# Graph attention with a residual layer norm on eight cores: three edits in the last four microseconds of work and at the last Q eviction

## What was changed

- In the last pass of the loop over units, VectorE takes the maxima of the third quarter, then evicts the last Q, then takes the maxima of the fourth quarter. Before, both maxima came ahead of the eviction.
- Of the four identity product pairs of the last group, that of the first graph stands between the second and the third of the last transposes. The other three stay behind the attention products.
- GpSimd's `shift` is made in one instruction from mean and rstd, of the first graph of each pair alone; `minus_mean` falls away.
- Of the last four graphs, ScalarE makes the results of the first and third and issues their stores itself; VectorE makes those of the second and fourth, and SyncE issues their stores.

```diff
             def store(b):
-                if FINAL <= b < NB - 1:
-                    sp.wait_ge(final_normed, b - FINAL + 1)
-                else:
-                    sp.wait_ge(normed, min(b, FINAL) + 1)
+                sp.wait_ge(normed, b + 1 if b < FINAL else FINAL + (b - FINAL) // 2 + 1)
                 sp.dma_start(out[b], row_cells(b)).then_inc(rows_stored[row_slot(b)], 16)
...
-            for b in range(FINAL, NB):
+            for b in range(FINAL + 1, NB, 2):
                 store(b)
...
             def final_scales(b):
 
-                two = slice(b % GB, b % GB + 2)
+                two, cell = slice(b % GB, b % GB + 2), slice(b % GB, b % GB + 1)
                 pool.wait_ge(mean_ready, b + 2)
                 nc.gpsimd.tensor_tensor(var_eps[:, two], mean_var[:, two, 1], eps[:],
                                         ALU.add).then_inc(var_ready, 2)
-                nc.gpsimd.tensor_scalar(minus_mean[:, two], mean_var[:, two, 0], -1.0, None,
-                                        ALU.mult).then_inc(minus_ready, 1)
                 pool.wait_ge(var_ready, b + 2)
                 nc.gpsimd.tensor_tensor(rstd[:, two], var_eps[:, two], minus_half[:],
                                         ALU.pow).then_inc(rstd_ready, 2)
-                pool.wait_ge(minus_ready, (b - FINAL) // 2 + 1)
                 pool.wait_ge(rstd_ready, b + 2)
-                nc.gpsimd.tensor_tensor(shift[:, two], minus_mean[:, two], rstd[:, two],
-                                        ALU.mult).then_inc(shift_ready, 2)
+                nc.gpsimd.tensor_scalar(shift[:, cell], mean_var[:, b % GB, 0:1], rstd[:, cell], -1.0,
+                                        ALU.mult, ALU.mult).then_inc(shift_ready, 1)
...
-                act.wait_ge(shift_ready, b - FINAL + 1)
+                act.wait_ge(shift_ready, (b - FINAL) // 2 + 1)
                 nc.scalar.activation(row_cells(b), o_bank(b), ACT.Identity, bias=shift[:, cell],
                                      scale=rstd[:, cell]).then_inc(final_normed, 1)
...
-            for b in range(FINAL, NB - 1):
+            for b in range(FINAL, NB, 2):
                 final_result(b)
+                act.wait_ge(final_normed, (b - FINAL) // 2 + 1)
+                act.dma_start(out[b], row_cells(b)).then_inc(rows_stored[row_slot(b)], 16)
...
                 masked_maxima(u, 0)
-                masked_maxima(u, 2)
-                q_out(u + 1)
+                if u < LAST - 1:
+                    masked_maxima(u, 2)
+                    q_out(u + 1)
+                else:
+                    masked_scores(u, 2)
+                    masked_scores(u, 3)
+                    maxima(u, 2)
+                    q_out(u + 1)
+                    maxima(u, 3)
...
-            result(NB - 1)
+            result(FINAL + 1)
+            result(FINAL + 3)
...
-            for i in range(GB):
-                probs_transposed(LAST, i)
+            probs_transposed(LAST, 0)
+            probs_transposed(LAST, 1)
+            add_rows(FINAL)
+            probs_transposed(LAST, 2)
+            probs_transposed(LAST, 3)
             attention_out(LAST, 0)
             attention_out(LAST, 1)
-            for b in range(FINAL, NB):
+            for b in range(FINAL + 1, NB):
                 add_rows(b)
```

More of the change, by code:

```diff
@@ L97, in gnn_attention @@
         shift = sb("shift", [P, GB])
-        minus_mean = sb("minus_mean", [P, GB])
         minus_half = sb("minus_half", [P, 2])
@@ L134, in gnn_attention @@
         rows_hi_ready, rows_lo_ready = sem("rows_hi_ready"), sem("rows_lo_ready")
-        minus_ready, shift_ready, final_normed = sem("minus_ready"), sem("shift_ready"), sem("final_normed")
+        shift_ready, final_normed = sem("shift_ready"), sem("final_normed")
         def w_staged(w, i):
```

## What the kernel has to compute

```python
# x: (128, 128, 512) float32, adj: (128, 128, 128) int32, 16 heads of 32
q, k, v = heads(x @ Wq + bq), heads(x @ Wk + bk), heads(x @ Wv + bv)
scores = einsum('bhqd,bhkd->bhqk', q, k) / sqrt(32)
scores = where(adj[:, None] == 0, -inf, scores)
attn = softmax(scores)
y = merge_heads(einsum('bhqk,bhkd->bhqd', attn, v)) @ Wo + bo
h = x + y
out = (h - mean(h)) / sqrt(var(h) + 1e-5)      # over the last 512
```

## Where the time went without the edit

| | |
|---|---|
| time, median of 3 runs | 266.12 us |
| the profiled execution's own time | 265.35 us |
| its span, first to last instruction, slowest core | 263.5 us |
| spans of the eight cores | 262.3 to 263.5 us |
| granted TensorE clock, mean of a core | 0.991 to 0.995 |
| TensorE busy | 252.3 us (96%) |
| VectorE busy | 206.0 us (78%) |
| ScalarE busy | 177.4 us (67%) |
| GpSimd busy | 61.2 us (23%) |
| chain that ended last: PE, DVE, DMA, SyncE's queue, ACT | 84%, 3%, 3%, 3%, 3% |

### Its profile

How to read it: one execution, slowest core, us unless ns; L and a number is a source line. 1 busy time by engine, 2 the same in 40 slices (tenths; PEclk the granted TensorE clock), 3 DMA queues, 4 the chain that set the end, 5 groups by cost and what they waited for, 6 DMA issues and landing times.

```text
span 263.5 us, 5778 instructions; the slowest of 8 cores (262.3 to 263.5 us)
## 1 busy us (share of the span) xinstructions
PE 252.3 (96%) x2084; PEld 205.8 (78%) x2084; DVE 206.0 (78%) x386; ACT 177.4 (67%) x649; POOL 61.2 (23%) x85
## 2 busy tenths in 40 slices
PE   7899999999999999999999999999999999989990
PEld 7678887887888878888887878888787888877760
DVE  2559999969869697987949598896959899899552
ACT  3658696898578492938759393856839675779523
POOL 1120100048630703013350522009800100201012
PEclk9999999999999999999999999999999999999997
DMA  6999001405130241303040110405200000200104
GB/s 155 280 320 299 25 4 51 110 0 133 30 101 0 59 113 42 92 0 92 0 132 0 44 51 0 133 0 124 79 2 1 13 29 0 82 1 4 40 2 159
DMA packets 11837, 18.48 MB, mean 70 GB/s; under 512 B 1440, under 2 KB 3488, under 8 KB 11808
## 3 DMA queue, kind: packets, MB, share of 16 engines
q1 hardware_dynamic: 11808, 18.10, 23.9%
HBM read 13.90 MB, written 4.19 MB: 69 GB/s over the span
## 4 chain that ended last, share of the span: by engine, by line
PE 84%; DVE 3%; DMA 3%; SPq 3%; ACT 3%; issue 2%; POOL 1%; POOLq 0%; DVEq 0%; ACTq 0%
PE kq_bank L710 29%; PE pT_bank L710 29%; PE pT_bank L786 11%; PE scores L771 6%; PE oy_bank L803 5%; DMA probs<-Wv 3%; PE scores L710 2%; ACT probs L417 1%; SPq L241 1%; SPq L245 1%; DVE probs L564 1%; DVE neg_max L550 1%; SPq L238 1%; PE kq_bank L803 1%; ACT rows L446 1%
## 5 line engine op out<-in xcount | busy, mean ns | idle before, releaser
L417 ACT ACTIVATE probs<-probs,neg_max 128x128 f32<-128x128 f32 x256 | 99.0, 390 | 5.0 <-DVE neg_max L550 5.0
L542 DVE TENSOR_TENSOR probs<-scores,mask_add 128x512 f32<-128x512 f32 x64 | 41.1, 684 | 21.6 <-PE scores L771 11.7
L564 DVE TENSOR_TENSOR probs<-probs,inv_sum 128x512 f32<-128x512 f32 x64 | 47.3, 739 | 2.2
L417 ACT ACTIVATION_READ_ACCUMULATOR probs<-probs,neg_max 128x1 f32 x256 | 48.3, 189 | 0.0
L427 ACT ACTIVATE probsT<-pT_bank 128x512 f32<-128x512 f32 x64 | 34.7, 594 | 17.4 <-PE pT_bank L786 17.3
L550 DVE TENSOR_REDUCE neg_max<-probs 128x4 f32<-128x512 f32 x64 | 40.7, 677 | 0.0
L410 ACT ACTIVATE k_all<-kq_bank,bias_cols 128x512 f32<-128x512 f32 x16 | 10.9, 684 | 44.1 <-PE kq_bank L710 44.1
L786 PE MATMUL pT_bank<-ident,probs 128*128 128x128 f32 x256 | 34.6, 277 | 0.5 <-ACT probsT L427 0.3
L786 PEld LDWEIGHTS pT_bank<-ident,probs 128*128 128x128 f32 x256 | 28.5, 140 | 5.4 <-issue 1.0
L339 POOL TENSOR_TENSOR var_eps<-mean_var,eps 128x1 f32<-128x1 f32 x12 | 2.3, 189 | 118.3 <-DVE mean_var L607 118.3
L710 PE MATMUL kq_bank<-xT_hi,wk_hi 128*128 128x512 f32 x64 | 25.6, 399 | 1.0 <-DVE xT_lo L520 0.9
(11 more groups left out here) (117 smaller groups left out, 438.7 us busy)
## 6 DMA issues: line engine op xcount, KB each, us to landing
rows<-x SPq DMA_DIRECT2D x16, 256.0 KB, 4.0
result<-rows SPq DMA_DIRECT2D x16, 256.0 KB, 2.3
x_raw<-xT SPq DMA_DIRECT2D x8, 256.0 KB, 3.1
probsT<-xT SPq DMA_DIRECT2D x4, 256.0 KB, 6.0
adj_in<-adj SPq DMA_DIRECT2D x16, 64.0 KB, 6.0
probs<-Wv SPq DMA_DIRECT2D x4, 256.0 KB, 8.7
rows<-xT SPq DMA_DIRECT2D x4, 256.0 KB, 8.4
probs<-Wk SPq DMA_DIRECT2D x2, 256.0 KB, 5.1
```

Of the source, the lines that this page charges most:

```text
L417: last = nc.scalar.activation(probs[two][:, h, :], probs[two][:, h, :], ACT.Exp, bias=neg_max[:, two, h:h + 1], accum_out=exp_sum[:, two, ...
L542: nc.vector.tensor_tensor(probs[u % 2][:, heads(i), :], scores[:, :, i * S:(i + 1) * S], mask_add[:, g % 2, i, :].unsqueeze(1).broadcast_t ...
L564: nc.vector.tensor_tensor(probs[two][:, heads(i), :], probs[two][:, heads(i), :], inv_sum[:, two, heads(i)].unsqueeze(2).broadcast_to([P, ...
```

## Measured

Change in run time: -0.42%.

The changed kernel took 264.52 us, the kernel before in the same comparison 265.33 us (medians of 11 runs each). The ratio is 0.9958, with an interval of 0.9940 to 0.9977: faster by 0.42%, or 1.1 us (0.6 to 1.6). The kernel before stood at 266.12 us in its first three runs and at 265.33 us over all eleven; one run of the changed kernel, at 297 us with one die at a lower clock, is left out of the ratio.

A forecast was written before the change was run, and what follows sets the result against it. VectorE's probabilities bound the eviction stretch (0 gained), TensorE the identity pair (0.35 us), results and queued store issues the tail (0.5 us). Together 0.85 us off 266.12 gave 265.3 us, range 264.9 to 265.9.

The forecast's parts named there:

- 0.85 us off 266.12: Whole kernel: 0.35 us and 0.5 us gained, taken off the kernel before's 266.12 us, giving 265.3 us.
- the identity pair: Between the last transposes: 0.46 us of products put in TensorE's idle gap, later transposes delayed about 0.1; 0.35 us gained.
- the tail: Last results and stores: shorter GpSimd scale chains, results split over ScalarE and VectorE, each with its own issuer; 0.5 us gained.
- The eviction: Last Q eviction: runs 0.6 us earlier, but TensorE's wait for VectorE's probabilities grows by 0.6 us; end gains nothing.
- Landing stays 2.2 to 2.6: End of kernel: landing of the last stores stays 2.2 to 2.6 us, as two pairs of stores overlap.
- The feared slower outcome: Last stores: ScalarE's issue costs over a microsecond or the new queue lands later, giving 266.8 us; slower overall had 0.09.

## Looking back

### Why the prediction was right in its sum and wrong in its range

The prediction took 0.85 us off the 266.12 us of the kernel before and said 265.3 us, 264.9 to 265.9. The kernel took 264.52 us.

**The step that failed is "0.85 us off 266.12": the level, not the 0.85.** The 266.12 us were three runs within 0.1 us of each other. Over eleven runs, those three among them, the kernel before came out at 265.33 us (264.84 to 266.75), and the changed one 0.81 us lower at the medians; by the ratio 0.9958 it is 1.1 us (0.6 to 1.6). The same subtraction from 265.33 gives 264.5. The table of the kernel before already held a sign: its profiled execution took 265.35 us. Nor is 265.33 a fixed level: in the two later comparisons the median of the kernel before was 265.87 us (34 runs) and 266.24 us (10 runs). So it moves by 0.9 us from one comparison to the next, nearly the width of the whole range; what moves it is not shown.

What the traces do show is how far the cores of one execution stand apart: in the profile before, the first score products start anywhere from 16.3 to 17.5 us on the eight cores and a later block of them from 57.3 to 58.5; from there on every core needs the same 60.64 us to a block further on. So this spread arises in the first 58 us, from what was not looked into, and the time is that of the slowest core.

**That the 0.85 came close is in part luck.** Two terms were off in opposite directions: the distances inside the cores give 0.45 us for the identity pair, forecast at 0.35, and 0.34 us for the tail, forecast at 0.5. Their sum is 0.79.

**The main cause of the gain** is the identity pair (two products that add the first graph's residual rows) in TensorE's idle gap between the last transposes (0.45 us), together with the last store's issue, which no longer stands in line behind another one (0.48 us, 0.15 of it given back at the landing). The means of eight cores show both: attention to last projection 2.61 us instead of 3.06, last result to the end of the last issue 0.37 instead of 0.85, and from there to the end 2.67 instead of 2.52. Together that is 0.78 us. With the pair alone the kernel took 0.9982 of the time before (0.9966 to 0.9998). With the edits to scales, results and stores alone it took 0.9993 (0.9983 to 1.0004), which by itself shows no gain; there the 0.48 us are seen in the distances.

**The eviction was forecast at nothing, and was nothing.** The last scores came 0.60 us earlier, but behind them TensorE needs probabilities that VectorE normalises, and VectorE's work up to there starts when ScalarE has written `oT_hi`, which the change does not move. TensorE's wait for the probabilities grew from 0.36 to 0.94 us, and the next attention product came at most 0.02 us sooner. With the eviction alone moved the kernel took 1.0002 of the time before (0.9990 to 1.0015).

**The pair was forecast at 0.35 and brought 0.45.** The forecast took off 0.46 for the two products and gave back 0.1 for a delay of the later transposes. The 0.46 was right; the delay did not occur. The later transposes start 1.37 us behind the first ones with the pair between and 1.38 without it: the two products fit in the time in which ScalarE evicts `probsT`, the transposed probabilities.

**The tail was forecast at 0.5 and brought 0.34, by other terms.** Scale chains on GpSimd shorter by 0.1 to 0.2 us each, and fewer results on ScalarE, were to end the results earlier. But the last result ends 6.63 us behind the start of the projection, as before (6.64). On core 4 the first chain did shorten, from 1.56 to 1.41 us, but the second, which the last result waits for, takes 1.41 us (1.42 before). In this chain `minus_mean` had cost almost nothing: from the start of `var_eps` to that of `rstd` it is 0.35 us with it and 0.33 without; and `shift` as one instruction takes 0.27 us instead of 0.19. Before, the last result was the third of three that ScalarE made one after another; now it is the second, waits for the second chain's `shift`, and by chance ends where the third ended. What did shorten is the line of issues: 0.48 us. "Landing stays 2.2 to 2.6" was off as well: ScalarE's stores land after 2.3 to 2.8 us.

**The second issuer was not what counted.** From the start of the last projection to the end it was 9.90 us with SyncE issuing all four stores of the changed kernel in the order of the graphs; with SyncE again, but the store of the graph that is ready last issued last, 9.73; with two issuers 9.67; before, 10.01. The Trainium skill, page "DMA: Bandwidth & Descriptors", section "Issuing engines are not separate DMA queues", says that transfers started by several engines run on the same 16 engines and that several issuers only save the time of initiating. The traces agree: issued as they became ready, from two queues or from one, the four stores moved at about 380 GB/s in one stretch, and one issuer lost 0.06 us.

Not tested is the kernel before with only its last two stores swapped. On core 4 its fourth graph's result ended at 259.62 us and its third's at 260.00, so the fourth could have been issued first. Whether the results had to be shared out anew for the tail's gain is therefore open.

The feared slower outcome, 266.8 us, needed an issue of over a microsecond on ScalarE or a later landing of the new queue's stores. The issue costs 0.34 to 0.38 us. The landing did get longer, by 0.15 us, but as much with SyncE alone issuing the stores as they became ready (2.64 us against 2.67), so the new queue is not its cause.

### What to carry to other kernels

Before an engine is fed earlier, look at what it waits for next: a wait in front of it that another engine sets swallows the whole gain, as the 0.60 us here. Work that is ready early and is needed late belongs in a gap where the engine waits anyway. At the end of a kernel, issue the stores in the order in which the results become ready, so that no other issue stands between the last result and its own; take a forecast's starting level from as many runs as the result will have, and forecast the difference rather than the level; and measure an effect of a few tenths of a microsecond as a distance inside each core, since the cores' spans differ by more than that.

### What was not expected of the hardware

- The distances inside a core repeat closely: of the eight cores, each gives 2.60 or 2.61 us from attention to projection after the change, while the attention product of unit 29 in the same executions starts anywhere from 229.2 to 230.4 us.
- On GpSimd the single instruction `shift` on one column (0.26 to 0.27 us) took longer than the product of two columns that it replaces (0.19 us).
- Four stores of 256 KB, issued as they became ready, moved at about 380 GB/s whether one queue or two carried them.
- SyncE's issue of a 256 KB store took 0.33 us alone and 0.43 to 0.45 us where another stood right ahead of it.
